# The entry of the first MoE: another way to the mean, the residual moved, GpSimd's subtractions placed behind the normalized input

## The edit

The row's mean is now made of two sums: that of the gated product (a second result of the product) and that of the input row (a reduction of its own, placed ahead of the wait for the last SSM product). The tanh gate is applied by ScalarE when it copies y_gate. xn is (y_gated - mean) + x in one instruction, unscaled, so epsilon is plain. The residual itself is a separate addition behind the statistics. GpSimd's two subtractions for the angles wait until xn is written. The diff is whole but for the line that declares the new one-column tiles.

```diff
@@ -450,6 +450,7 @@
                 ch.behind()
                 ch.then(pool.tensor_scalar(ang_part[:, :], turns[:, :], -ROUND, part, ALU.add, ALU.mult))
                 ch.behind()
+                pool.wait_ge(norm["m0"]["xn_ready"], 1)
                 ch.then(pool.tensor_tensor(ang, ang, ang_part[:, :], ALU.subtract),
                         ang_ready if part == TWO_PI_LO else None)
 
@@ -486,8 +487,7 @@
 
             def norm_rstd(k):
                 act.wait_ge(norm[k]["stats_ready"], 1)
-                ch.then(act.activation(ln_var[k][:, :], mv[k][:, 1:2], ACT.Ln,
-                                       bias=eps_scaled if k == "m0" else eps))
+                ch.then(act.activation(ln_var[k][:, :], mv[k][:, 1:2], ACT.Ln, bias=eps))
                 ch.behind()
                 ch.then(act.activation(rstd[k][:, :], ln_var[k][:, :], ACT.Exp, scale=-0.5), norm[k]["rstd_ready"])
 
@@ -575,7 +575,8 @@
             widen_c(3)
             decays(11, 15)
             act.wait_ge(ygate_turned, 1)
-            ch.then(act.activation(y_gate[:, :], YGATE_BANK[:, 0:D], ACT.Copy), ygate_copied)
+            act.wait_ge(gate_ready, 1)
+            ch.then(act.activation(y_gate[:, :], YGATE_BANK[:, 0:D], ACT.Identity, scale=gate[:, 0:1]), ygate_copied)
 
             def experts(k):
                 s, n = moe[k], MOE[k]["chunks"]
@@ -786,14 +787,15 @@
             dve.wait_ge(hc_used, GROUPS - 2)
             ch.then(dve.tensor_tensor(hc[:, 1, 1, :, :], states[:, 1, 1, :, T:L],
                                       c_wide[:, NS - 1:NS, :].broadcast_to([P, HALVES, T]), ALU.mult), hc_by_dve)
+            dve.wait_ge(ld_x, 16)
+            ch.then(dve.tensor_reduce(x_sum[:, :], x_in[:, :], AX.X, ALU.add))
             dve.wait_ge(hc_used, GROUPS)
             dve.wait_ge(ygate_copied, 1)
             dve.wait_ge(gate_ready, 1)
-            dve.wait_ge(ld_x, 16)
-            ch.then(dve.tensor_tensor(y_gated[:, :], Y_SSM[:, 0:D], y_gate[:, :], ALU.mult))
-            ch.behind()
-            ch.then(dve.scalar_tensor_tensor(xs["m0"][:, :], y_gated[:, :], gate[:, 0:1], x_in[:, :], ALU.mult, ALU.add,
+            ch.then(dve.scalar_tensor_tensor(y_gated[:, :], Y_SSM[:, 0:D], 1.0, y_gate[:, :], ALU.mult, ALU.mult,
                                              accum_out=m0_sum[:, :]))
+            ch.behind()
+            ch.then(dve.tensor_scalar(m0_mean[:, :], m0_sum[:, :], x_sum[:, :], 1.0 / D, ALU.add, ALU.mult))
 
 
             def keys_turned():
@@ -882,9 +884,10 @@
 
 
             ch.behind()
-            ch.then(dve.tensor_scalar(xn[:, :], xs["m0"][:, :], float(D), m0_sum[:, :], ALU.mult, ALU.subtract),
+            ch.then(dve.scalar_tensor_tensor(xn[:, :], y_gated[:, :], m0_mean[:, :], x_in[:, :], ALU.subtract, ALU.add),
                     norm["m0"]["xn_ready"])
             norm_stats("m0", xn)
+            ch.then(dve.tensor_tensor(xs["m0"][:, :], y_gated[:, :], x_in[:, :], ALU.add))
 
             dve.wait_ge(q_mean_ready, 1)
             ch.then(dve.tensor_tensor(w_q[:, :, :], w_q[:, :, :],
```

More of the change, by code:

```diff
@@ L229, in program @@
         stats_b, mv_b = sb("stats_b", [P, 6]), sb("mv_b", [P, 2])
-        m0_sum, m1_mean = sb("m0_sum", [P, 1]), sb("m1_mean", [P, 1])
+        x_sum, m0_sum, m0_mean, m1_mean = (sb(n, [P, 1]) for n in ("x_sum", "m0_sum", "m0_mean", "m1_mean"))
         ld_first, ld_rows, ld_mixer, ld_x, ld_const, ld_kv, ld_wq, ld_at = (
@@ L791, in _ @@
             dve.wait_ge(gate_ready, 1)
-            dve.wait_ge(ld_x, 16)
-            ch.then(dve.tensor_tensor(y_gated[:, :], Y_SSM[:, 0:D], y_gate[:, :], ALU.mult))
+            ch.then(dve.scalar_tensor_tensor(y_gated[:, :], Y_SSM[:, 0:D], 1.0, y_gate[:, :], ALU.mult, ALU.mult,
+                                             accum_out=m0_sum[:, :]))
             ch.behind()
-            ch.then(dve.scalar_tensor_tensor(xs["m0"][:, :], y_gated[:, :], gate[:, 0:1], x_in[:, :], ALU.mult, ALU.add,
-                                             accum_out=m0_sum[:, :]))
+            ch.then(dve.tensor_scalar(m0_mean[:, :], m0_sum[:, :], x_sum[:, :], 1.0 / D, ALU.add, ALU.mult))
             def keys_turned():
```

## The program it belongs to

```python
x = x + tanh(g_xattn[0]) * L0_xattn(ctx, layernorm(x), ...)   # SSM: y = (scan + D * u) * silu(z)
x = x + tanh(g_ffn[0]) * L0_ffn(layernorm(x), ...)            # first MoE
x = x + tanh(g_xattn[1]) * L1_xattn(layernorm(x), ctx, ...)   # attention with rotary angles
x = x + tanh(g_ffn[1]) * L1_ffn(layernorm(x), ...)            # second MoE
# layernorm(x) = (x - mean(x)) / sqrt(var(x) + 1e-5), over 256 features
```

## Where the time went without the edit

| what | us |
|---|---|
| median of 3 runs (lowest to highest) | 115.11 (114.67 to 116.42) |
| profiled execution, its time | 116.4 |
| profiled execution, span of the slowest core | 114.5 |
| spans of the 8 cores in it | 111.5 to 114.5 |
| PE busy, of the span | 100.5 (88%) |
| DVE (VectorE) busy | 72.4 (63%) |
| ACT (ScalarE) busy | 71.0 (62%) |
| POOL (GpSimd) busy | 39.9 (35%) |
| L1095, 80 gate and up products: busy, idle before them | 27.2, 0.0 |
| L824, reduction of 128 x 512 on DVE | 0.68 |
| first sine of the angles (L597, ACT) starts at | 44.44 |
| router's logits (L836, DVE) start at | 42.67, after 1.19 idle |

### Its profile

How to read it: one execution, slowest core, us unless ns; L and a number is a source line. 1 busy time by engine, 2 the same in 40 slices (tenths; PEclk the granted TensorE clock), 3 DMA queues, 4 the chain that set the end, 5 groups by cost and what they waited for, 6 DMA issues and landing times.

```text
span 114.5 us, 2034 instructions; the slowest of 8 cores (111.5 to 114.5 us)
## 1 busy us (share of the span) xinstructions
PE 100.5 (88%) x707; PEld 64.7 (56%) x707; DVE 72.4 (63%) x169; ACT 71.0 (62%) x148; POOL 39.9 (35%) x73
## 2 busy tenths in 40 slices
PE   5969659779647899999999999899999999999990
PEld 2524525447536555576769844546665545567870
DVE  0395999999999658990522138399787344733101
ACT  4189799977944176785739641789998617233210
POOL 7231269999997890000000005556510000000000
PEclk9999999999999999888899999999999999998999
DMA  2999999999999995003177800000000000000001
GB/s 62 237 245 302 263 332 333 341 310 312 327 352 331 311 315 214 6 0 95 43 200 172 172 11 3 0 6 0 6 0 6 0 0 3 0 0 0 6 0 46
DMA packets 5690, 15.35 MB, mean 134 GB/s; under 512 B 848, under 2 KB 2512, under 8 KB 5584
## 3 DMA queue, kind: packets, MB, share of 16 engines
q1 hardware_dynamic: 5680, 15.21, 44.0%
HBM read 14.69 MB, written 0.52 MB: 133 GB/s over the span
## 4 chain that ended last, share of the span: by engine, by line
PE 61%; DVE 22%; ACT 7%; issue 5%; POOL 1%; DVEq 0%; POOLq 0%
PE bank L1095 23%; PE bank L1118 11%; DVE room L776 11%; PE bank L1200 4%; PE bank L967 4%; DVE room L761 3%; PE bank L1190 3%; PE bank L1108 3%; PE bank L1161 3%; PE bank L1056 2%; ACT room L643 2%; PE bank L1151 2%; ACT room L649 2%; PE bank L985 1%; PE bank L1236 1%
## 5 line engine op out<-in xcount | busy, mean ns | idle before, releaser
L1095 PE MATMUL bank<-w_gu,xnt 128*128 128x384 f32 (+4 forms) x80 | 27.2, 490 | 0.0
L1095 PEld LDWEIGHTS bank<-w_gu,xnt 128*128 128x128 f32 x80 | 15.7, 202 | 9.0 <-issue 3.7
L967 PE MATMUL bank<-warm 128*128 128x512 bf16 x65 | 17.7, 402 | 1.2 <-DVE mean_of L697 1.2
L776 DVE TENSOR_TENSOR_SCAN room<-bank,room 128x512 f32<-128x512 f32 x16 | 18.2, 1201 | 0.1
L874 DVE SCALAR_TENSOR_TENSOR moe_room<-moe_room,weight,bank 128x176 f32<-128x176 f32 (+9 forms) x25 | 7.7, 357 | 15.6 <-ACT moe_room L592 15.5
L541 ACT ACTIVATE bank<-delta,a_col 128x255 f32<-128x255 f32 x32 | 13.6, 466 | 3.4 <-DVE room L776 2.4
L1118 PE MATMUL bank<-w_down,moe_room 128*128 128x256 f32 (+1 forms) x56 | 14.5, 400 | 0.0
L592 ACT ACTIVATE moe_room<-bank,rstd_m 128x384 f32<-128x384 f32 (+2 forms) x10 | 5.5, 555 | 13.4 <-PE bank L1095 13.3
L1056 PE MATMUL bank<-ident_f,room 128*128 128x128 f32 x64 | 9.0, 286 | 4.9 <-POOL room L427 4.9
L418 POOL TENSOR_TENSOR room<-du,b_wide 128x1024 f32<-128x1024 f32 x5 | 11.8, 2362 | 2.4 <-DVE du L751 2.4
L909 DVE TENSOR_REDUCE mx<-bank 128x2 f32<-128x512 f32 x16 | 10.0, 684 | 2.5 <-PE bank L1161 2.4
(11 more groups left out here) (180 smaller groups left out, 144.7 us busy)
## 6 DMA issues: line engine op xcount, KB each, us to landing
w_gu<-in_gu SPq DMA_DIRECT2D x6, 768.0 KB, 16.4
w_down<-in_down SPq DMA_DIRECT2D x8, 384.0 KB, 16.3
k_stack<-scratch SPq DMA_DIRECT2D x8, 192.0 KB
w_gu<-in_gu SPq DMA_DIRECT2D x1, 777.0 KB, 10.4
w_gu<-in_gu SPq DMA_DIRECT2D x1, 776.0 KB, 16.7
kvs<-in_kv SPq DMA_DIRECT2D x1, 514.0 KB, 6.5
w_down<-in_down SPq DMA_DIRECT2D x2, 256.0 KB, 18.1
w_gu<-in_gu SPq DMA_DIRECT2D x1, 512.0 KB, 16.7
```

The source lines that it names most:

```text
L776: ch.then(dve.tensor_tensor_scan(states[:, g % 3, j, :, :].rearrange("p e l -> p (e l)"), DA_BANKS[n % 3][:, :], dbu(g)[:, j, :, :].rearra ...
L967: pe.matmul(spare[:, 0:FILL], warm[:, 0:P], warm[:, 0:FILL], start=True, stop=True)
L1095: last = pe.matmul(banks[c % 2][:, 0:cols.stop - cols.start], xnt[:, e, :], w[:, e, cols], start=(e == 0), stop=(e == 1))
```

## Timing with the edit

New time over old: 0.990, so faster.

| | before | after |
|---|---|---|
| median of 20 runs, us | 115.48 | 114.19 |
| lowest to highest, us | 114.45 to 124.0 | 113.5 to 115.33 |
| time of the profiled execution, us | 116.4 | 114.1 |
| spans of the 8 cores in it, us | 111.5 to 114.5 | 110.7 to 111.5 |

The ratio is 0.990, 95% interval 0.9875 to 0.9924: 0.9 to 1.4 us less. It leaves out the executions in which one die ran at a lower clock than the other or the time was over 1.5% above the fastest.

The account below looks back on a forecast made before the run. One serial VectorE chain was taken to hold up the first MoE; cutting it from 1.80 to about 1.25 us gains 0.55 us, nearly whole at the end: 114.5 us, range 113.9 to 115.2 us, within 2% at 0.96.

Parts of the forecast that it names:

- The long residual: VectorE's residual with row sum before the change: 0.87 us, longer mostly because it overlaps GpSimd's two-operand subtraction.
- the 0.45 us that the prediction missed: Residual with row sum took 0.87 us, a like instruction with two SBUF operands 0.42 us; most put down to GpSimd.
- The sum of the new chain: VectorE, gated product to first transpose: product 0.48, sum reading 0.06, mean 0.19, centring 0.42, with hand-overs about 1.25 us.
- the centring: Last VectorE step before the transposes, subtraction and addition in one: 0.42 us, free of GpSimd.
- The room for what was added: Input's row sum fits VectorE's 0.80 us of idle time; the residual's addition ends before the router's logits come.
- The angles: GpSimd's result, claimed to come some 0.7 us later, against a use at 44.4 us.
- The size of the gain: From scan's end to first MoE: 0.55 us off the chain, reaching the end nearly whole as TensorE has no gap.

## Review

### Why the prediction was right, and where it was not

**The direction and the range.** Forecast were 114.5 us in 113.9 to 115.2 us, within 2%; measured were 114.19 us, ratio 0.990 (0.9875 to 0.9924). That the two times lie so close is partly luck: the forecast took 0.6 us off the 115.11 us of three executions, while twenty gave 115.48 us before and the gain was about twice as large. The main cause: the serial chain on VectorE between the SSM's last product and the MoE's first transpose went from 1.80 to 1.26 us, and TensorE, which has no gap behind it, passed that on whole (68.54 us and 68.55 us from the transposes to the final addition). With the chain padded back to 1.84 us the changed kernel took 124.17 us beside 124.08 us for the kernel before; unpadded it took 123.53 us.

**The long residual was put down to GpSimd: right.** Only making GpSimd's subtractions wait, with the old arithmetic, brought the residual with row sum from 0.87 to 0.48 us and the ratio to 0.9962 (0.9938 to 0.9986). So GpSimd cost 0.39 of the 0.45 us that the prediction missed against the 0.42 us of a like instruction. The new sums without that wait shortened the chain by 0.39 us. Both save partly the same time, so together it is 0.54 us.

**The sum of the new chain: right, though two terms in it were wrong.** Forecast were 1.25 us, measured 1.26 us. The gated product was put at 0.48 us because it reads PSUM, and took 0.42 us; the centring was put at 0.42 us because it reads SBUF alone, and took 0.49 us. What sets the 0.06 us is not the memory: the instructions of this form whose scalar is a one-column tile take 0.48 us (also the residual with its gate column, 0.48 us from SBUF), those with a constant 0.42 us. In the kernel before, the same holds with PSUM ("bank") as the source; the last number ahead of the second bar is the mean in ns, first with a constant, then with the gate column:

```profile
L733 DVE SCALAR_TENSOR_TENSOR room<-bank,room 128x256 f32<-128x256 f32 x2 | 0.8, 420 | 0.0
L881 DVE SCALAR_TENSOR_TENSOR x_out<-bank,gate,x_m 128x256 f32<-128x256 f32 x1 | 0.5, 484 | 2.9 <-PE bank L1118 2.9
```

The errors cancelled.

**The room for what was added: right.** The input's row sum took 0.41 us and left 0.47 us of the wait. The late residual took 0.57 us (GpSimd beside it) and the next step, on the query weights, ended at 41.58 us, ahead of the logits at 42.26 us. The angles came 1.16 us later, not 0.7 us, and still 2.0 us before their use.

**The size of the gain: the step that missed.** "What the chain gives up should reach the end nearly whole" made the chain the whole sum, 0.55 to 0.6 us, where the comparison showed 0.9 to 1.4 us. A term was not in it: the change also makes the centred rows 256 times smaller, and the prediction does not mention it. TensorE's granted clock answers to it. With only the factor 256 put back, in the copies of the transposed rows, 72 of 80 cores ran at a granted clock of 0.81 from the MoE on, against 14 of 48 of the changed kernel on the same chip, and 90 of 104 of the kernel before. A core at that clock needs 10 us more. On that chip the time followed: 123.95 us changed, 124.68 us with the factor put back and 124.72 us before, although the chain stayed short. On another chip (124.08 us before, 123.53 us changed) the chain alone is enough for the gain.

In the main comparison the dips are short: in one execution of before, cores 0 and 1 took 27.3 us and cores 2 and 3 26.6 us from the first MoE's transposes to the attention's, where the other four took 25.2 us. That the remaining 0.3 to 0.9 us there come from such dips is an inference: no kernel with the factor put back ran where the dips are short, and the clocks of its cores are known for one execution of before only.

The Trainium skill, "TensorE: Matmul & The Clock Gate", section "Seeing it yourself", tells of a peak-current limiter at 13/16 of the clock that depends on the data. The rows agree with both: the granted clock is 0.81 to 0.82 there, and numbers 256 times as large change how often it comes. It also says that the limiter takes a whole die; here it took pairs of cores, as in an execution with cores 4 and 5 at 121.0 and 121.3 us (clock 0.87 and 0.88) and cores 6 and 7 at 111.3 and 111.1 us (0.985), and the measurement decides.

### What to carry to other kernels

When an instruction on the serial chain takes twice what its twins take, look at what the neighbour engine runs in those microseconds before blaming the instruction: one wait on GpSimd, whose result was due over 3 us later, gave 0.40 of the 0.54 us. Two repairs of one spot don't add, so cost each with the other in place. And a factor that is carried along for convenience may not be free of effect once it goes through TensorE: count the cores at a lower clock in many executions, and compare spans at equal clock.

### What was not expected of the hardware

- A VectorE instruction with two SBUF operands that met a GpSimd subtraction already under way ended 0.28 us after it, whether it had started 0.14, 0.24, 0.39 or 0.44 us behind it.
- The size of the numbers changes the granted clock: 29% of the cores low with centred rows of ordinary size, 90% with the same rows times 256, with the same order and step lengths. Dividing them in the kernel before gave 67% against 87%, which is not clear of noise.
- Chips differ in this more than kernels do: the kernel before took 115.48 us in the main comparison, 124.08 and 124.72 us on two others.
